# Layer 0's residual carried by the convolution, its result kept in phase order, and the last additions written by rows

## The diff under test

The reference's `x + conv(gn(x))` is computed as one convolution. The centre tap of each filter gets `sqrt(var)` added (variance times inverse root, in C1W), and ScalarE's scaling of the result adds the group's mean as a bias (MCM), so that what goes to DRAM is layer 0's whole result. It comes back into X itself, in phase order, and there is no YN; the additions on VectorE and GpSimd are gone, and so is the store of X to `layer0`: the first image's chunks are fetched from `convolved`, of which there is one for each image. Group statistics of tiles 0 to 2 are taken one pack earlier. One of the two Toeplitz matrices and V share VB. In layer 1, bR comes into the matrix WR's product is kept in (4 small products of RB and the identity), the last additions read both operands in phase order and write rows (the innermost step of the output is 4 elements), and the outputs leave in pairs of chunks with 128 neighbouring pixels (512 bytes) as the smallest piece; in the second image tiles 0 to 2 leave whole. The ring for fetched chunks has 4 places where it had 8.

```diff
@@ -75,18 +74,16 @@
 OUTS = CT * CHUNKS
-O_RING, O_LEAD = 8, 5
+IN_RING, OUT_RING = 4, 3
 XS_SIZE = 4096
 YPITCH = GC * HW + CHUNK
-LAST_OUT = 2
-RAW_SLOTS = 6
 NR = 4
...
 AHEAD = 3
-ADD_AT, MEASURE_AT = 5, 6
-POOL_ADDS = 2
-MEAN_AT, VAR_AT = 2 * PPT - 1, 2 * PPT + 2
+MEASURE_AT = 5
+MEAN_AT, VAR_AT = 2 * PPT - 2, 2 * PPT + 1
+CENTRE = KK // 2
 Y_HALF = PPT // 2
@@ -178,39 +175,40 @@
-        YN = sb("YN", [P, HW], F32)
+        VB = sb("VB", [P, 2 * HW], F16)
         CWT = sb("CWT", [P, 2 * HW], F16)
         CW = CWT[:, :].rearrange("p (l h t o) -> p l h t o", l=2, h=2, t=CT)
-        V = YN[:, :]
+        V = VB[:, :].bitcast(F32)
+        SCM, MCM = (V[:, at:at + C // GC] for at in (PACK * TOEP // 2, PACK * TOEP // 2 + C // GC))
+        C1W = V[:, PACK * TOEP // 2 + 2 * C // GC:PACK * TOEP // 2 + 2 * C // GC + CT * KK].rearrange("p (t k) -> p t k", t=CT)
+        assert PACK * TOEP // 2 + 2 * C // GC + CT * KK <= HW
         W1 = N[:, CT * PHASED:CT * PHASED + 2 * CT * QKV]
...
         S_AT, S_RING = PHASED, 2
-        T1_AT = S_AT + S_RING * SREC
-        assert T1_AT + PACK * TOEP <= (CT - 1) * PHASED
+        assert S_AT + S_RING * SREC <= (CT - 1) * PHASED
+        NO = N[:, 0:2 * CT * HW].bitcast(F32)
         W1f = N[:, (CT - 1) * PHASED:(CT - 1) * PHASED + 2 * CT * QKV].bitcast(F32).rearrange("p (t k) -> p t k", t=CT)
...
         GT = XS[:, 0:2 * C].bitcast(F32)
-        GD = XS[:, 2 * C:2 * C + 2 * MID].bitcast(F32)
         RAW = sb("RAW", [P, (R_RING - 1) * PAIR * PACK * RROW], F16)
-        ARENA = PACK * TOEP + PAIR * PACK * RROW
+        ARENA = PACK * TOEP + PAIR * PACK * RROW + P
         TW = sb("TW", [P, ARENA], F16)
...
         raw = RAW[:, :]
-        assert RAW_SLOTS * CHUNK * 2 <= (R_RING - 1) * PAIR * PACK * RROW
-        STG = [raw[:, k * 2 * CHUNK:(k + 1) * 2 * CHUNK].bitcast(F32) for k in range(RAW_SLOTS)] + [
-            XS[:, k * 2 * CHUNK:(k + 1) * 2 * CHUNK].bitcast(F32) for k in (2, 3)]
+        assert OUT_RING * 2 * CHUNK * 2 <= (R_RING - 1) * PAIR * PACK * RROW and 8 * CHUNK <= XS_SIZE
+        OUT2 = [raw[:, k * 4 * CHUNK:(k + 1) * 4 * CHUNK].bitcast(F32) for k in range(OUT_RING)]
@@ -226,10 +224,7 @@
-        YD = nc.dram_tensor("convolved", [C // GC, YPITCH], F32)
-        X1D = nc.dram_tensor("layer0", [C, HW], F32)
-        layer0 = X1D.ap().rearrange("(t p) n -> p t n", p=P)
+        YD = [nc.dram_tensor(f"convolved{i}", [C // GC, YPITCH], F32) for i in range(B)]
         arena = TW[:, :]
@@ -237,7 +232,10 @@
         tail = max(4 * NT * KK, NR * 4 * QKV)
-        assert tail + 4 * CHUNK <= ARENA and Y_RING == 2 and NR == 4
+        assert tail + 6 * CHUNK <= ARENA and Y_RING == 2 and NR == 4
+        X1IN = [XS[:, k * 2 * CHUNK:(k + 1) * 2 * CHUNK].bitcast(F32) for k in range(1, IN_RING)] + [
+            arena[:, tail + 4 * CHUNK:tail + 6 * CHUNK].bitcast(F32)]
+        GD = arena[:, 0:2 * MID].bitcast(F32)
@@ -412,10 +407,17 @@
-        def residual(t, c):
-            return (bass.AP(X, t * HW + c, [[CT * HW, P], [W, SV], [SV * W, AV], [SH, AH]]),
-                    bass.AP(YN, c * PIX, [[HW, P], [SH * PIX, SV], [AH, AV], [1, AH]]))
+        def in_phases(v):
+            return v.rearrange("p (s a h) -> p s a h", s=SH, a=AV)
+        def in_rows(v, rows, r):
+            return v.rearrange("p (a v h s) -> p v s a h", a=AV, v=rows, s=SH)[:, r]
+        def out_rows(i, t, j):
+            return out[i, t * P:(t + 1) * P, :].rearrange("c (a r) -> c a r", a=AV)[:, :, j * W:(j + 2) * W]
@@ -435,7 +437,7 @@
-            return (N, CT * NROW, T1_AT) if k % T_RING else (TW, ARENA, 0)
+            return (VB, 2 * HW, 0) if k % T_RING else (TW, ARENA, 0)
@@ -447,24 +449,34 @@
-        def y_in_place(p0, p1, g):
-            return bass.AP(YN, (p0 * PC + g) * HW, [[GC * HW, (p1 - p0) * PACK], [HW // SV, SV], [1, HW // SV]])
-        def y_landed(i, t):
-            return (i * (2 * CT + 1) + 2 * t + 2 + (t == CT - 1)) * GC * 16
-        def y_stored(t, p0, p1, g):
-            return bass.AP(YD, (t * PPT + p0) * PACK * YPITCH + g * SH * PIX,
-                           [[YPITCH, (p1 - p0) * PACK], [GC * SH * PIX, SV], [1, SH * PIX]])
+        def x1_in_place(t, p0, p1, g):
+            return bass.AP(X, (p0 * PC + g) * CT * HW + t * HW,
+                           [[GC * CT * HW, (p1 - p0) * PACK], [CHUNK, SV], [1, CHUNK]])
+        def x1_whole(i, t):
+            return (i + 1) * (2 + (t == CT - 1)) * GC * 16
+        def x1_stored(i, t, p0, p1, g):
+            return bass.AP(YD[i], (t * PPT + p0) * PACK * YPITCH + g * CHUNK,
+                           [[YPITCH, (p1 - p0) * PACK], [GC * CHUNK, SV], [1, CHUNK]])
+        def x1_chunk(i, t, j):
+            return bass.AP(YD[i], t * PPT * PACK * YPITCH + j * GC * CHUNK,
+                           [[YPITCH, P // GC], [CHUNK, GC], [1, CHUNK]])
+        def pairs_out(u):
+            return len(range(u % OUT_RING, OUTS // 2, OUT_RING)), u // OUT_RING
         def uses(ring, k, of=PACKS):
             return len(range(k % ring, of, ring)), k // ring
-        KTf = YN[:, 0:CT * KK].rearrange("p (t k) -> p t k", t=CT)
+        KTf = V[:, 0:CT * KK].rearrange("p (t k) -> p t k", t=CT)
@@ -481,13 +493,7 @@
                 t, j = divmod(k, CHUNKS)
-                sp.wait_ge(out_stored[k % O_RING], (i * (OUTS // O_RING) + k // O_RING + 1) * 16)
-                sp.dma_start(STG[k % O_RING], layer0[:, t, j * CHUNK:(j + 1) * CHUNK]
-                             ).then_inc(x1_in[k % O_RING], 16)
-            for r in range(O_RING):
-                sp.sem_inc(out_stored[r], 16)
+                sp.dma_start(X1IN[k % IN_RING], x1_chunk(i, t, j)).then_inc(x1_in[k % IN_RING], 16)
@@ -591,26 +597,17 @@
                     apart(sp)
-                sp.wait_ge(x1_added, (i + 1) * CT * ADDS)
-                apart(sp)
                 for g in range(GC):
-                    sp.dma_start(y_in_place(Y_HALF, PPT - 2, g), y_stored(CT - 1, Y_HALF, PPT - 2, g)).then_inc(y_in, 16)
+                    sp.dma_start(x1_in_place(CT - 1, Y_HALF, PPT - 2, g), x1_stored(i, CT - 1, Y_HALF, PPT - 2, g)
+                                 ).then_inc(x1_landed[CT - 1], 16)
                 for s in range(Y_RING):
...
                 for g in range(GC // 2, GC):
-                    sp.dma_start(y_in_place(PPT - 2, PPT, g), y_stored(CT - 1, PPT - 2, PPT, g)).then_inc(y_in, 16)
+                    sp.dma_start(x1_in_place(CT - 1, PPT - 2, PPT, g), x1_stored(i, CT - 1, PPT - 2, PPT, g)
+                                 ).then_inc(x1_landed[CT - 1], 16)
                 if more:
-                    sp.wait_ge(y_in, y_landed(i, CT - 1))
-                    apart(sp)
-                    for t in range(CT):
-                        sp.wait_ge(x1_added, (i * CT + t + 2) * ADDS)
-                        apart(sp)
-                        sp.dma_start(layer0[:, t, :], X[:, t, :]).then_inc(x1_stored, 16)
-                    sp.wait_ge(x1_stored, (i + 1) * CT * 16)
-                    apart(sp)
                     sp.wait_ge(xn_pool, (i + 1) * (32 - ACT_PIECES))
@@ -620,31 +617,34 @@
                     apart(sp)
-                    for k in range(O_RING):
+                    for k in range(IN_RING):
                         fetch(i, k)
...
                         sp.wait_ge(o_added, (i + 1) * OUTS + k + 1)
-                        dst = out[i, t * P:(t + 1) * P, j * CHUNK:(j + 1) * CHUNK]
-                        sp.dma_start(dst, STG[k % O_RING]).then_inc(out_stored[k % O_RING], 16)
-                        if O_RING <= k + O_LEAD < OUTS:
-                            fetch(i, k + O_LEAD)
+                        if k % 2:
+                            slot2 = OUT2[k // 2 % OUT_RING].rearrange("p (a r) -> p a r", a=AV)
+                            sp.dma_start(out_rows(i, t, j - 1), slot2).then_inc(out_stored[k // 2 % OUT_RING], 16)
+                        if k + IN_RING < OUTS:
+                            fetch(i, k + IN_RING)
                 else:
-                    for k in range(0, OUTS, LAST_OUT):
-                        t, j = divmod(k, CHUNKS)
-                        sp.wait_ge(o_added, (i + 1) * OUTS + k + LAST_OUT)
-                        at = slice(j * CHUNK, (j + LAST_OUT) * CHUNK)
-                        sp.dma_start(out[i, t * P:(t + 1) * P, at], X[:, t, at]).then_inc(last_stored, 16)
+                    for t in range(CT - 1):
+                        sp.wait_ge(o_added, (i + 1) * OUTS + (t + 1) * CHUNKS)
+                        sp.dma_start(out[i, t * P:(t + 1) * P, :], NO[:, t * HW:(t + 1) * HW]).then_inc(last_stored, 16)
+                    for j in range(0, CHUNKS, 2):
+                        sp.wait_ge(o_added, (i + 1) * OUTS + (CT - 1) * CHUNKS + j + 2)
+                        rows = NO[:, (CT - 1) * HW:CT * HW].rearrange("p (a r) -> p a r", a=AV)[:, :, j * W:(j + 2) * W]
+                        sp.dma_start(out_rows(i, CT - 1, j), rows).then_inc(last_stored, 16)
             for i in range(B - 1):
...
```

(120 more changed lines are left out.)

9 lines of the change are left out of this document (removed).

## The program it belongs to

```python
def L0(x):                       # x: (16, 512, 64, 64) float32, n = 4096 pixels
    key = softmax(einsum('bchw,oc->bohw', x, K_w) + K_b, over pixels)
    filters = einsum('bcn,bnk->bck', x, key)          # a 7 x 7 filter for each image and channel
    filters = mix(filters, conv0_w) + conv0_b
    filters = relu(layernorm(filters) * ln_w + ln_b)
    filters = mix(filters, conv1_w) + conv1_b
    return depthwise_conv(x, filters, padding=3)      # float32
def L1(x):
    A = WA x + bA;  Bm = softmax(WB x + bB, over m);  Vm = softmax(WV x + bV, over m)   # m = 128
    return WR (einsum('bmn,bkn->bmk', A, Bm) Vm) + bR
def gn(v):                       # 32 groups of 16 channels
    return (v - mean) / sqrt(var + 1e-5)
x = x + L0(gn(x))
x = x + L1(gn(x))
```

## Baseline

| what | value |
|---|---|
| time, median of 3 runs | 835.85 us (832.56 to 838.66) |
| the profiled execution's own time | 841.32 us |
| span of its slowest core, core 2 | 839.6 us (cores 820.1 to 839.6) |
| TensorE matmul busy | 623.6 us, 74% |
| VectorE busy | 593.1 us, 71% |
| ScalarE busy | 384.4 us, 46% |
| GpSimd busy | 253.7 us, 30% |
| mean granted TensorE clock of core 2 | 0.892 of full speed |
| chain that ended last, shares of the span | PE 37%, DVE 24%, DMA 17%, ACT 9%, issue 6% |
| DMA packets, bytes, mean rate | 133338, 151.76 MB, 181 GB/s |

### One profiled run, no edit

One profiled execution on the slowest core, in us unless ns is written; L12 is line 12 of the kernel. 1 busy time (PEld: TensorE's weight loads), 2 busy tenths in 40 slices (PEclk: granted clock), 3 DMA queues, 4 the chain that ended last, 5 costly groups with the idle time before them and its releaser, 6 DMA issues.

```text
span 839.6 us, 19375 instructions; the slowest of 8 cores (820.1 to 839.6 us)
## 1 busy us (share of the span) xinstructions
PE 623.6 (74%) x7812; PEld 516.8 (62%) x7812; DVE 593.1 (71%) x1071; ACT 384.4 (46%) x891; POOL 253.7 (30%) x214
## 2 busy tenths in 40 slices
PE   0235864887866878689987785589577996969988
PEld 0234854887866876356643485689577895537643
DVE  4776664656849697889878766445767978786457
ACT  0767760212123366386686566122113356568520
POOL 2876030003014142352378601000404211464210
PEclk9987885999878999889999897799898898969999
DMA  8826125989694855949159992699988684000027
GB/s 275 310 117 247 32 44 164 229 206 276 147 238 114 212 138 188 338 125 338 41 180 281 311 357 82 194 248 224 236 205 204 160 219 121 26 1 2 1 103 298
DMA packets 133338, 151.76 MB, mean 181 GB/s; under 512 B 42880, under 2 KB 108928, under 8 KB 127872
## 3 DMA queue, kind: packets, MB, share of 16 engines
q1 hardware_dynamic: 90464, 118.28, 46.8%
q10 hardware_dynamic: 42784, 32.24, 15.2%
HBM read 81.27 MB, written 69.21 MB: 179 GB/s over the span
## 4 chain that ended last, share of the span: by engine, by line
PE 37%; DVE 24%; DMA 17%; ACT 9%; issue 6%; SPq 3%; ACTq 3%; POOL 0%; DVEq 0%; POOLq 0%
PE bank L1679 12%; PE bank L1705 12%; DMA YN<-convolved 4%; DMA XS<-normalized 4%; DVE X L1378 4%; DVE TW L1367 4%; PE bank L1780 4%; DMA convolved<-YS 4%; DVE N L1146 3%; PE bank L1605 3%; DVE N L1367 3%; SPq L548 3%; ACTq L978 2%; PE bank L1625 2%; DVE ST L1189 2%
## 5 line engine op out<-in xcount | busy, mean ns | idle before, releaser
L1679 PE MATMUL bank<-XS,TW 128*128 128x120 f16 (+1 forms) x2304 | 154.0, 235 | 66.9 <-DVE TW L1367 41.9
L1679 PEld LDWEIGHTS bank<-XS,TW 128*128 128x128 f16 x2304 | 149.5, 107 | 69.8 <-issue 44.2
L988 ACT ACTIVATE YS<-bank,SCM 128x128 f32<-128x128 f32 x256 | 72.9, 366 | 227.0 <-PE bank L1679 161.7
L1705 PE MATMUL bank<-N 128*128 128x384 f16 x768 | 150.1, 345 | 13.2 <-DVE N L1158 13.2
L1679 PE MATMUL bank<-XS,N 128*128 128x120 f16 (+1 forms) x2304 | 141.3, 225 | 17.9 <-DVE N L1367 15.5
L1679 PEld LDWEIGHTS bank<-XS,N 128*128 128x128 f16 x2304 | 137.3, 101 | 19.0 <-issue 18.1
L1705 PEld LDWEIGHTS bank<-N 128*128 128x128 f16 x768 | 78.4, 103 | 64.0 <-DVE N L1158 13.0
L725 POOL TENSOR_TENSOR X<-X,YN 128x1024 f32<-128x1024 f32 x8 | 31.5, 3966 | 242.6 <-DMA YN<-convolved 242.6
L1367 DVE COPY TW<-RAW 32x1536 f16<-32x1536 f16 x88 | 56.0, 637 | 52.1 <-PE bank L1679 37.0
L836 ACT ACTIVATE N<-X,NRM 128x512 f32<-128x512 f32 (+1 forms) x96 | 72.8, 806 | 35.5 <-DMA convolved<-YS 15.3
L1189 DVE BATCH_NORM_STATS2 ST<-X 128x6 f32<-128x512 f32 x128 | 80.2, 685 | 4.1 <-DMA X<-x 3.2
(11 more groups left out here) (159 smaller groups left out, 997.2 us busy)
## 6 DMA issues: line engine op xcount, KB each, us to landing
XS<-normalized SPq DMA_DIRECT2D x64, 288.0 KB, 5.8
X<-x SPq DMA_DIRECT2D x16, 1024.0 KB, 15.9
convolved<-YS ACTq DMA_DIRECT2D x64, 256.0 KB, 5.2
YN<-convolved ACTq DMA_DIRECT2D x56, 256.0 KB
RAW<-filters SPq DMA_DIRECT2D x160, 60.0 KB, 3.9
normalized<-N SPq DMA_DIRECT2D x4, 2304.0 KB, 9.2
normalized<-N SPq DMA_DIRECT2D x8, 1152.0 KB, 16.1
layer<-X SPq DMA_DIRECT2D x4, 2048.0 KB, 14.8
```

The costliest lines, as they stand in the source:

```text
L988: act.activation(YS[:, s, at], bank[k % B_RING][:, at], ACT.Copy, scale=SCM[:, n:n + 1]).then_inc(ys_ready, 1)
L1679: mm = pe.matmul(o, lhs, rhs, start=(n == 0 and wl == 0 and xl == 0), stop=(n == len(blocks) - 1 and wl == 1))
L1705: mm = pe.matmul(o, pixels(1, t, nt, lo), wt[:, t, :], start=(fresh and t == tiles[0] and lo == 0 and wt is W1h), stop=(last and t == tile ...
```

## On the chip

The edit saved 3.1% of the run time.

| | before | changed | ratio, 95% interval |
|---|---|---|---|
| time, median | 836.72 us (832.56 to 838.66, 4 runs) | 810.64 us (805.98 to 813.35, 4 runs) | 0.9689 (0.9628 to 0.975) |
| span of each core in the profiled execution | 820.1 to 839.6 us | 795.3 to 811.6 us | |
| granted TensorE clock of the slowest core | 0.892 | 0.895 | |
| VectorE busy | 593.1 us | 528.8 us | |
| ScalarE busy | 384.4 us | 407.2 us | |

The change made the kernel 3.1% faster. To find where the 26 us come from, I cut the span of each core at the first and last matmul of each kind and took the median over the eight cores for each stretch.

What follows compares the result with a forecast made beforehand. The prediction took TensorE in the convolution to be paced in part by VectorE's building of Toeplitz matrices. Gains of about 34 us less 11 us lost in output stages gave about -23 us: 813 us, range 793 to 831 us.

Steps and rivals of the forecast that it cites:

- The additions between packs: In the convolutions, 16 residual additions on VectorE between packs, 37 us, are removed; half counted as gain, 18 us.
- The tails: Behind each image's last pack, the chain of waits through additions, 6.29 and 6.32 us, goes: all 12.6 us gained.
- The store that is gone: Dropping the store of layer 0's result relieves the DMAs before the next load: 3 us gained, an estimate.
- The last stage: Final output stage: additions writing with step 4 take about 1.15 us each, tiles leave later and whole: 6 us lost.
- The first image's output stage: Fetch ring of 4 places, fetch of 6.90 us with an addition behind it, about 1.9 us a chunk: 5 us lost.
- The way to the other side: Convolution idle time stays (DMAs, clock), 12.6 us saved, output stages lose 10+ us each: near 843 us; slower chance 0.07.

## Looking back

### Why the prediction came out

The prediction was 813 us and the median is 810.64 us. The direction and the main cause were right, but the sum behind it was off in two large steps of opposite sign, so that the number came so close is in part luck.

**The additions between packs.** The prediction counted half of their 37 us on VectorE, 18 us, since TensorE's idle time would in part pass to the DMAs or the clock. This step failed. The convolutions of the two images became 22.0 and 18.9 us shorter, 40.9 us. The additions are the main cause of the gain: with VectorE's and GpSimd's additions cut to 16 elements in the kernel before (2339 to 204 ns for one of VectorE's), and nothing else edited, the convolutions became 23.4 and 21.6 us shorter and the kernel ran at 0.9449 of its time. Three things were missed.

First, VectorE's additions came in bursts, and a burst costs most of its length. VectorE builds a Toeplitz matrix for each pack of 16 channels, there are two such matrices, and TensorE does a pack in 4.20 us. With 8 passes an image of the same shape put back between the changed kernel's packs, 17.3 us of VectorE, two passes, four measurements and a build took 8.8 us for one pack, and TensorE's idle time in the two convolutions grew by 12.6 and 12.7 us.

Second, the idle time did not pass to the DMAs (their waits in the convolutions were 13.0 and 9.0 us, then 11.5 and 10.9 us), and the clock did the opposite of what was assumed. It took nothing from the gain but added to it: with fewer waits the granted clock in the convolutions rose from 0.908 and 0.913 to 0.950 and 0.951, and the same matmuls took 6.5 and 5.1 us less, 12 of the 40.9 us. In the run with VectorE's passes put back it fell to 0.900 and 0.910, and the matmuls took 6.2 and 5.4 us more. With both parts the convolutions grew by 18.3 and 19.7 us. That this is close to the passes' own 17.3 us is a coincidence of the two parts. The size is also not sure: the whole kernel became 12.4 us slower by the ratios to the kernel before, and 23.9 us by the spans.

Third, GpSimd's 8 additions were not in the sum at all. With 8 GpSimd passes put back too, the convolutions grew by another 11.9 and 6.8 us. VectorE's copies that build a matrix take 552 ns each, but 3 us beside a GpSimd addition. In the kernel before, four copies that need 2.31 us took 9.00 us in one such place and TensorE waited 5.42 us for them; over both images the copies lost 15.3 to 18.2 us a core in this way. The Trainium skill, SBUF — State Buffer, section Who interferes with whom, describes the port pair that the two engines hold against each other; the copies of up to 3127 ns beside GpSimd agree with it. The mean of 2339 ns from which the prediction took its 37 us has this in it as well: most of VectorE's additions took 2.0 to 2.1 us, and two, in the packs where GpSimd's began, 4619 and 4586 ns.

How the gain splits among the three is not exact, as the passes that were put back stood at other packs than the additions had.

**The tails.** The prediction counted all of the 12.6 us for which the chain of waits went through the additions behind the last packs. This step failed as well: from the last convolution matmul to the last projection it took 93.6 and 94.6 us before and 95.0 and 94.4 us after. With the additions cut to slivers in the kernel before it took 94.5 and 94.4 us, and with passes of the same shape put back there in the changed kernel only 2.1 and 1.5 us more. What was missed is that the length of this stretch hangs on the packs ahead of it. With the packs slowed again by passes between them, and no additions behind the last, it took 87.8 and 88.1 us, 5.8 and 6.5 us less than in the kernel before: near the 6.3 us counted for each image, though about half of it was TensorE's busy time at a higher clock. When the packs are fast, the eviction of the last one by ScalarE comes late and TensorE waits 6.1 us for it; with slow packs, in the kernel before and in that run, it is 0 to 2.4 us. With 8 of ScalarE's copies an image cut short, that wait fell to 4.3 us and the stretch by 1.8 and 1.6 us. So ScalarE's work is part of what took the gain; what the rest of it is stays open. Taken together, the prediction had a gain of 30.6 us for packs and tails, and 39.7 us were measured.

**The store that is gone.** The prediction gave it 3 us as an estimate. No run isolates it, and no stretch shows it. HBM writes fell by 8.39 MB, but with the store kept and the additions cut the convolutions and tails were as short as in the changed kernel, and from the last product of the first image to the first convolution matmul of the second it took 63.0 us before and 63.9 us after.

**The last stage.** The prediction estimated 1.15 us for an addition that writes with a step of 4, 37 us for 32 of them, and counted 6 us with the tiles that leave whole. The time from the last product to the end grew by 5.5 us, but the sum behind the 6 us was off in both parts. The additions took 1107 ns, up from 751, as estimated, yet they overlap and began 0.92 us apart, 29.6 us for all; they end 1.7 us later against the last product than before. The larger part, 3.9 us, are the last stores: from the last addition to the end it took 7.0 us, where it took 3.1. With contiguous writes, and longer pieces in the last tile's stores, an addition took 692 ns and 2.5 of the 5.5 us came back, 1.7 in the additions and 0.7 in the stores. Why the stores stay slow was not tested by itself; in both kernels they are issued behind a tile of 2 MB, and take 6.3 to 6.5 us to land instead of 2.9. So the 6 us were met in part by luck.

**The first image's output stage.** The prediction counted 5 us for a ring of 4 places and a fetch of 6.90 us. The stage went from 47.1 to 52.1 us, and the chain of waits goes through fetches of 4.8 to 6.4 us with an addition behind each. With contiguous additions 50.6 us remained, so most of it is not the additions. That the fetches carry it is likely and not shown; a deeper ring was not tried.

**The way to the other side.** The prediction's worst case had TensorE's idle time held by the DMAs and the clock. The DMAs did take the first place among TensorE's waits, but only because the waits for Toeplitz matrices went: in the convolutions these fell from 16.9 and 19.3 us to 3.4 and 4.5 us, and the idle time as a whole from 30.5 and 28.8 us to 16.3 and 15.4 us.

### What to carry to other kernels

When an engine feeds another through a ring of two, work in bursts on it can cost most of its length even where the engine is idle over a quarter of the time: here 17.3 us of passes cost about 13 us of waiting in each image. Compare what it has to do between two deliveries with what the consumer takes for one. Waits of TensorE cost twice here, once as waits and once as a lower granted clock behind them, so look at the clock of the stretch and not of the whole span. Count what the second engine's share does to the first, too. A wait on the chain behind a stage is not worth its length if other work, until then hidden behind that stage, comes out when the stage gets shorter.

### What the runs showed of the hardware

- A VectorE copy of 32x1536 float16, 552 ns in the median, took up to 3127 ns while GpSimd ran a pass with two inputs in SBUF. In both kernels that were looked at, on all cores, each copy so held ended 0.41 to 0.42 us after the GpSimd instruction beside it.
- The 72 matmuls of a pack took 4.20 us at a granted clock of 1.00 (2.4 GHz), and 5.97 us in a stretch with a granted clock of 0.71, part of it at 1.2 GHz, after TensorE had stood idle for 5.63 us.
- A VectorE addition of 512 float32 from a bank and SBUF took 692 ns with a contiguous output and 1107 ns with an output step of 4 elements, 16 bytes, the inputs alike. Back to back the ones of 1107 ns began 0.92 us apart, so they overlap. The Trainium skill, SBUF — State Buffer, section Door 1: The DMA port swizzle, tells of 16-byte lines, of which an access that goes to a new one pays; the trace agrees, with 1107 against 692 ns.
- ScalarE's eviction of 128x128 float32 took 366 ns as a copy with a scale and 454 ns as an identity with a scale and a bias by partition, 88 ns more. The table of scales also lies in another tile, VB, in the second case, so the two are not told apart.
